# Causal self-attention: fewer query columns in the weighted sums on the diagonal

## The diff under test

In `weigh`, for the steps that hold the diagonal, key tile i of the unit is multiplied with the query columns from 16 i on only: 128, 112, 96, 80, 64, 48, 32 and 16 columns, where all eight took 128. Output and moving data start at the same column. The probabilities left out are those of queries that lie ahead of the whole key tile, which the mask has made zero. The first key tile, which starts the accumulation, keeps 128 columns. Loads of weights, semaphores, and the order of work stay as they are.

```diff
@@ self_attend
+        def unseen(q, i):
+
+            j, u, _ = steps[q]
+            return i * ROWS_PER_TILE if u == j % NO else 0
+
...
                     for h in range(2):
                         hd = (2 * p + h) * SD
-                        mm = pe.matmul(o_bank[j % 2][h * SD:(h + 1) * SD, u * P:(u + 1) * P], v[:, k, hd:hd + SD],
-                                       probs_t[:, q % 2, h, i * P:(i + 1) * P], start=(i == 0), stop=(k == tiles[-1]))
+                        mm = pe.matmul(o_bank[j % 2][h * SD:(h + 1) * SD, u * P + unseen(q, i):(u + 1) * P], v[:, k, hd:hd + SD],
+                                       probs_t[:, q % 2, h, i * P + unseen(q, i):(i + 1) * P],
+                                       start=(i == 0), stop=(k == tiles[-1]))
```

## The program it belongs to

```python
def _L1_attn_ref(x, Wq, Wk, Wv, Wo, rel_emb):
    ...
    attn = jnp.einsum('bhtd,bhsd->bhts', q, k) * scale
    ...
    attn = attn + bias.transpose(2, 0, 1)[None]
    causal = jnp.triu(jnp.ones((t, t), dtype=bool), k=1)
    attn = jnp.where(causal[None, None], -jnp.inf, attn)
    attn = jax.nn.softmax(attn, axis=-1)
    out = jnp.einsum('bhts,bhsd->bhtd', attn, v).transpose(0, 2, 1, 3).reshape(b, t, H * D)
    return jnp.einsum('btf,ef->bte', out, Wo)
...
x = x + _L0_attn_ref(_layernorm(x, axis=-1), ...)
x = x + _L0_xattn_ref(ctx_1024, _layernorm(x, axis=-1), ...)
x = x + _L0_ffn_ref(_layernorm(x, axis=-1), ...)
x = x + _L1_attn_ref(_layernorm(x, axis=-1), ...)
x = x + _L1_xattn_ref(_layernorm(x, axis=-1), ctx_1024, ctx_1024, ...)
x = x + _L1_ffn_ref(_layernorm(x, axis=-1), ...)
```

## The kernel as it stood

| | |
|---|---|
| measured times, 3 runs | 1400.46, 1505.87, 1511.36 us |
| median | 1505.87 us |
| profiled execution, its own time | 1398.79 us |
| its span on the slowest core | 1397.0 us |
| TensorE matmul, busy | 1127.3 us (81%) |
| VectorE, busy | 1075.7 us (77%) |
| ScalarE, busy | 834.6 us (60%) |
| GpSimd, busy | 522.9 us (37%) |
| spans of the 8 cores | 1393.3 to 1397.0 us |
| weighted sums (L2572) run from | 1115.5 to 1271.5 us |

### Its profile

How to read it: one execution, slowest core, us unless ns; L and a number is a source line. 1 busy time by engine, 2 the same in 40 slices (tenths; PEclk the granted TensorE clock), 3 DMA queues, 4 the chain that set the end, 5 groups by cost and what they waited for, 6 DMA issues and landing times. The chain is left out here.

```text
span 1397.0 us, 23019 instructions; the slowest of 8 cores (1393.3 to 1397.0 us)
## 1 busy us (share of the span) xinstructions
PE 1127.3 (81%) x9025; PEld 516.9 (37%) x9026; DVE 1075.7 (77%) x1423; ACT 834.6 (60%) x1441; POOL 522.9 (37%) x315
## 2 busy tenths in 40 slices
PE   5688788678676688599999999992699999995584
PEld 2222132132121134123333232331477777773252
DVE  5889999999999866868878887847766755563873
ACT  4587667767757526456666666672277755553372
POOL 1999989999999942000000000012300000002002
PEclk9899789899878588599999999995799999997596
DMA  6354452553546228400000000001010200004300
GB/s 173 77 121 107 106 136 78 135 123 90 136 106 160 76 62 189 92 1 2 2 1 2 1 2 1 1 2 21 16 54 24 80 5 9 5 9 81 96 3 8
DMA packets 51989, 83.60 MB, mean 60 GB/s; under 512 B 10552, under 2 KB 31690, under 8 KB 51882
## 3 DMA queue, kind: packets, MB, share of 16 engines
q1 hardware_dynamic: 49786, 82.13, 23.6%
q10 hardware_dynamic: 2096, 0.01, 0.1%
HBM read 60.19 MB, written 6.20 MB: 48 GB/s over the span
## 5 line engine op out<-in xcount | busy, mean ns | idle before, releaser
L1434 ACT ACTIVATE xa_att_probs<-psum 128x512 f32<-128x512 f32 (+1 forms) x468 | 256.8, 595 | 149.9 <-PE psum L1348 147.9
L788 DVE TENSOR_TENSOR_SCAN ssm_h<-psum,ssm_state,ssm_dbx 128x512 f32<-128x512 f32 x256 | 307.5, 1263 | 20.7 <-ACT psum L669 8.8
L556 POOL TENSOR_TENSOR ssm_dbx<-ssm_u,ssm_rows 128x1024 f32<-128x1024 f32 x128 | 299.4, 2363 | 13.0 <-DVE ssm_h L788 9.0
L1490 DVE TENSOR_REDUCE xa_att_tops<-psum 128x2 f32<-128x802 f32 (+1 forms) x240 | 223.5, 982 | 55.0 <-PE psum L1304 54.8
L906 PE MATMUL psum<-ssm_h,ssm_sum_states 128*64 128x512 f32 x512 | 179.1, 753 | 87.9 <-DVE ssm_h L797 64.1
L669 ACT ACTIVATE psum<-ssm_delta,ssm_a_neg 128x512 f32<-128x512 f32 x256 | 172.4, 686 | 90.1 <-DVE ssm_h L788 89.2
L1531 POOL TENSOR_TENSOR xnT<-xnT 128x512 f32<-128x512 f32 (+1 forms) x10 | 11.7, 1168 | 440.8 <-DVE xnT L1521 440.8
L1348 PE MATMUL psum<-xa_qs,xa_ks 128*32 128x512 f16 (+1 forms) x2040 | 155.6, 370 | 4.4 <-DVE xa_qs L1496 4.1
L1370 PE MATMUL psum<-xa_att_probs,xa_att_ones 128*32 128x512 f32 (+3 forms) x1040 | 128.0, 558 | 0.3 <-ACT xnT L1417 0.3
L564 POOL TENSOR_TENSOR ssm_h<-ssm_h,ssm_rows 128x1024 f32<-128x1024 f32 (+1 forms) x64 | 120.5, 1883 | 3.6 <-ACT ssm_state L682 3.5
L906 PEld LDWEIGHTS psum<-ssm_h,ssm_sum_states 128*64 128x64 f32 x512 | 39.9, 160 | 217.5 <-DVE ssm_h L797 88.2
(11 more groups left out here) (284 smaller groups left out, 1776.7 us busy)
## 6 DMA issues: line engine op xcount, KB each, us to landing
ssm_rows<-ssm_bc_rows SPq DMA_DIRECT2D x128, 256.0 KB, 3.9
ssm_delta<-early SPq DMA_DIRECT2D x28, 256.0 KB, 4.1
ssm_u<-early SPq DMA_DIRECT2D x28, 256.0 KB, 5.8
xa_qs<-xa_q_scratch SPq DMA_DIRECT2D x12, 256.0 KB, 9.7
xa_ks<-xa_k_scratch SPq DMA_DIRECT2D x3, 800.5 KB
xa_ks<-context_keys_scratch SPq DMA_DIRECT2D x3, 800.5 KB, 10.5
X<-in_x SPq DMA_DIRECT2D x4, 512.0 KB, 10.7
early<-in_ctx_t SPq DMA_DIRECT2D x2, 800.5 KB, 7.5
```

Source lines behind the costliest of these rows:

```text
L556: pool.tensor_tensor(dbx[:, s % 2, i:i + 2, :], u[:, half, i:i + 2, :], rows[:, s % ROWS, 0:1, :].to_broadcast([P, 2, W]), ALU.mult).then_ ...
L788: dve.tensor_tensor_scan(h[:, s % HS, i, :], da_bank[(s * ND + i) % DA][:, :], dbx[:, s % 2, i, :], state[:, at:at + 1], ALU.mult, ALU.add ...
L1434: act.activation(probs[0:rows, at % PROBS, i * TOGETHER:(i + 1) * TOGETHER, :].rearrange("p h q -> p (h q)"), score_place(n)[0:rows, :], A ...
L1490: dve.tensor_reduce(tops[:, pair, qt, :, c], out[:, :, 0:width], AX_X, ALU.max).then_inc(freed, 1)
```

## Measured

The edit saved 0.78% of the run time.

| | before | after |
|---|---|---|
| measured time, median of 20 runs each | 1400.49 us | 1390.19 us |
| lowest and highest | 1398.77 and 1511.36 us | 1387.80 and 1402.27 us |
| profiled execution, its own time | 1398.79 us | 1389.98 us |
| span of core 0 in it | 1397.0 us | 1387.4 us |
| weighted sums of core 0, from their first start to their last | 156.0 us | 146.4 us |

The ratio of the times is 0.9922, with a 95% interval of 0.9902 to 0.9943: 10.9 us less, between 8 and 14. The median of before over three runs, 1505.87 us, came of two slow executions, and the ratio leaves such executions out.

The account below looks back on a forecast made before the run. The prediction took TensorE as the bound where the change acts: from 1400 us, about 8 us saved on narrowed matmuls less 1 us of waits, so 7 us net, gave 1393 us, between 1386 and 1401.

Parts of the forecast that it names:

- TensorE sets the pace: Weighted sums: TensorE issues in order, so nearly all of the saving of about 8 us lies on the path.
- The floor under narrow matmuls: Narrowed weighted sums: the weight load or a fixed instruction cost keeps records near 30 ns, unmet above about 70 columns.
- The saving on TensorE: 512 narrowed records of 16 steps cost 28 us; 12 us would go by columns alone, about 8 us with the floor.
- One microsecond given back as waits: Scores waiting for VectorE's addition, and the combined output's transpose with less work ahead of it, return 1 us: 7 us net.
- The way to no gain: Weighted sums: the weight load is already the whole pitch of the records, so the time stays at 1400 us.
- The way to slower: The two heads' overlapping matmuls serialise on their loads when narrow: 512 records at 65 instead of 55 ns, about 1405 us.

## Review

### Why the prediction was right

The main cause: in the attend stage of self-attention TensorE is the bound and issues in program order, and what the runs of weighted sums got shorter came off the stage, 9.6 us of 9.7. The 16 diagonal steps became 0.60 to 0.61 us shorter each, 9.7 us in all; the stretch from the first to the last start of the weighted sums fell from 156.0 to 146.4 us on core 0, and the kernel from 1400.49 to 1390.19 us (ratio 0.9922, 0.9902 to 0.9943, or 8 to 14 us).

**TensorE sets the pace, so its saving lies on the path: right, and shown.** The sign of it ahead of the result was in the earlier trace rows: TensorE busy for 67.81 and 66.77 of 70 us, no other engine for more than 42.00. With the same staircase put on the eight steps off the diagonal in place of the sixteen on it, the stretch fell by 5.0 us, 0.62 us a step. Those steps end no job, so an earlier end of a job doesn't explain the gain. With 16 columns in nearly all matmuls of all 24 steps it fell by 17.8 us. VectorE's wait for the scores in this stage shrank from 62.0 to 53.6 us with the change: VectorE had slack there.

**The floor under narrow matmuls: right in kind and nearly in size.** The prediction put it at 30 ns for a record, an estimate that it worked out from none of its rows, and left open whether the load of weights or a fixed cost of an instruction makes it. In the timelines before, with 16 columns in all steps and with the staircase stopped at 64, all at a granted clock of 1.00, 16 records of 128 columns start (1.09 - 0.27) / 15 = 55 ns apart, 16 records of 16 columns (0.64 - 0.21) / 15 = 29 ns, and 16 records of 64 columns (0.69 - 0.22) / 15 = 31 ns. So from 64 columns down to 16 only 2 ns more were won. The floor goes with the columns of weights: with 16 columns in nearly all matmuls and 32 in place of 64 columns of v loaded, the records started 17 ns apart and their loads 15 ns. The load and the output were narrowed together there, so which of the two makes it was not shown.

**The saving on TensorE, given as 8 us: mis-sized.** It measured 9.7 us. Part of this was arithmetic. By the prediction's own figures, records at 55 ns and a floor of 30, the eight widths cost 54.5 x (1 + 0.875 + 0.75 + 0.625) + 4 x 30 = 297 ns where eight full ones cost 436, and 139 ns x 64 records of each width is 8.9 us. The other 0.8 us is 0.05 us for each of the 16 steps. The floor measured 29 ns and not 30, which is 0.02 us of it. Most of the rest lies behind a run: from the start of its last record to the next instruction of TensorE, 0.21 us passed before and 0.14 us after the change, where the sum had only the 25 ns between 55 and 30. By columns alone the saving would have been 12 us; the floor keeps 2.3 of them.

**One microsecond given back as waits: wrong.** The wait of the scores for VectorE's addition was 4.3 us before and 4.4 us after, and the transpose of the combined output still followed the shorter run at once, 1.29 us after its start. That second delay exists, but appears only further down: with 16 columns in nearly all matmuls it was 0.08 us for each of eight jobs. Without this term, and with 9.7 in place of 8, the sum becomes 1400.5 - 9.7 = 1390.8 us, against 1390.19 measured. The forecast of 1393 us lay 3 us too high and inside its range.

**The way to no gain, that the weight load is already the whole distance between records: refuted for matmuls of 128 columns, while the narrow ones keep the distance of their loads.** The prediction took it as a sign that 32 loads fill 1.73 us, hardly less than the matmuls. But those loads only kept the matmuls' pace: in a narrowed step the same 32 filled 1.26 us, and 1.11 us with 16 columns in nearly all matmuls. With 16 columns in all steps, loads of 64 columns followed each other every 27 ns and their records every 29 ns, so such loads don't bind records that are 55 ns apart. With half of the weights the loads came every 15 ns and the records every 17 ns.

**The way to slower, that the two heads' matmuls would serialise when narrow: refuted.** Narrower records followed each other as fast as wider ones or faster, from 55 ns down to 29.

### What to carry to other kernels

Cutting dead columns from a matmul was worth nearly its share of the columns here only while the distance between records stayed above a floor, 29 ns with 64 columns of weights and 17 ns with 32: the wide half of a step (128 to 80 columns, 104 in the mean) fell from 1.03 to 0.87 us, the narrow half (64 to 16, 40 in the mean) only from 1.03 to 0.58. Read that distance from runs of equal records in the timeline, not from the mean duration of one, which fell only from 280 to 209 ns here while the distance fell from 55 to 29. And when an experiment mixes two kinds of record in one run, don't judge it by the length of the run: here a distance that was nearly halved came to 0.06 us of 1.21, because each change of kind cost about as much as ten of the narrower records saved. To see whether a saving may reach the end, compare the stage's windows: an engine busy 67 of 70 us at a granted clock of 1.00 with few waits of its own passed all of it on here. To verify so small a change, measure the stretch of its stage on each core, which here agreed within 0.2 us, when the whole time moves by more than that from run to run.

### What the runs showed of the hardware

Float32 weighted sums whose two heads write to different halves of the output partitions passed at one record every 55 ns with 128 columns, every 31 ns with 64 and every 29 ns with 16, each with its own load of 64 weight columns, which lasts 137 ns and overlaps with others. With 32 weight columns, and so half of the outputs, those with 16 columns of moving data passed every 17 ns. Each change between 64 and 32 weight columns inside a run took about 0.1 us (an estimate: 0.23 us for the two of a run), so that the run became only 0.06 us shorter. And the length of a stage in which TensorE ran at a granted clock of 1.00 was the same on cores whose whole spans differed by nearly 20 us: 151.0 to 151.1 us on cores with spans of 1389 to 1408 us.
